# Partial sums joined ahead of the scan, a unit loop written out, and work handed from VectorE to ScalarE in a four-layer graph kernel

## What was changed

In the dense stages the two matmuls that joined the halves of the sums (`combine`) go. ScalarE copies the low sums only, VectorE adds them to the high and middle ones on all 128 partitions, the scan runs on 128 partitions, and the halves are joined by the matmul that turns the rows, against `two_eye` (two identity matrices, one above the other). In the node stages ScalarE multiplies by the node factors and makes the copies of the high and middle planes; VectorE keeps the two subtractions, with a lag of some groups, and some operations on parts of a group are joined into one on the whole group. In the second part of the last layer the loop over units is written out, ScalarE makes the copies of the keys (`qtwice`), the mask is read from its table without a copy, and the unit sums rotate over four PSUM banks in place of two. In the first part only semaphore names and counts change.

```diff
@@ -280,7 +279,7 @@
             nonlocal words
             words += n
             return RF[:, words - n:words]
-        sum_hm, sum_lo = region(512), region(512)
+        sum_parts, sum_lo = region(512), region(512)
         scan_t = [region(512) for _ in range(2)]
         scan_k = [region(512) for _ in range(2)]
         out_rows = [region(GB * D).rearrange("p (b f) -> p b f", f=D) for _ in range(2)]
...
@@ -738,8 +737,7 @@
                 n = g + l * DG
                 wait(e, "rows_scanned", n - 1)
                 gate(e)
-                e.dma_start(scan_k[u][0:D, :], keep_lin[bass.ds(g * (GB * P), GB * P)]
-                            .rearrange("(a n) -> a n", a=1).partition_broadcast(D)).then_inc(sem(f"keep_in{u}"), 16)
+                e.dma_start(scan_k[u], brow(keep_lin[bass.ds(g * (GB * P), GB * P)])).then_inc(sem(f"keep_in{u}"), 16)
                 for s, (h, a, nr) in enumerate(SLICES):
                     if isinstance(g, int) and g == 0 and s == BYTE_BUFS - 1:
                         wait(e, "planed", (l + 1) * NGROUPS)
...
@@ -756,20 +754,14 @@
 
         def dense_tensor(e, l):
 
-            def combine(n):
-                wait(e, "sums_out", n + 1)
-                wait(e, "rows_scanned", n)
-                gate(e)
-                e.matmul(bk[0][0:D, :], two_eye[:, :], sum_hm, start=True, stop=False, skip_group_check=True)
-                e.matmul(bk[0][0:D, :], two_eye[:, :], sum_lo, start=False, stop=True, skip_group_check=True)\
-                    .then_inc(sem("combined"), 1)
 
             def turn_rows(n, u):
                 wait(e, "rows_scanned", n + 1)
                 wait(e, "rows_out", n)
                 gate(e)
                 for k in range(GB):
-                    last = e.transpose(bk[1][:, k * D:(k + 1) * D], scan_t[u][0:D, k * P:(k + 1) * P], ident[0:D, 0:D])
+                    last = e.matmul(bk[1][:, k * D:(k + 1) * D], scan_t[u][:, k * P:(k + 1) * P], two_eye[:, :],
+                                    start=True, stop=True)
                 last.then_inc(sem("rows_turned"), 1)
 
             def high_mid(u, t, part):
...
@@ -802,12 +794,9 @@
                             last = high_mid(u, h * RH + a + c + 1, part[:, :, c + 1, :])
                     last.then_inc(sem("slice_used"), 1)
                     if not (isinstance(g, int) and g == 0):
-                        if s == 3:
-                            combine(n - 1)
-                        if s == 7:
+                        if s == 5:
                             turn_rows(n - 1, 1 - u)
             groups(e, group)
-            combine(l * DG + DG - 1)
             turn_rows(l * DG + DG - 1, (DG - 1) % 2)
 
         def dense_scalar(e, l):
...
@@ -819,12 +808,11 @@
                 e.activation(out_rows[u], bk[1][:, 0:GB * D].rearrange("p (b f) -> p b f", f=D), ACT.Copy)\
                     .then_inc(sem("rows_out"), 1)
 
-            def sums_out(n, u):
+            def lows_out(n, u):
                 wait(e, "slice_used", n * len(SLICES) + len(SLICES))
-                wait(e, "combined", n)
-                gate(e)
-                e.activation(sum_hm, tp[u][:, :], ACT.Copy)
-                e.activation(sum_lo, om[u][:, :], ACT.Copy).then_inc(sem("sums_out"), 1)
+                wait(e, "sums_out", n)
+                gate(e)
+                e.activation(sum_lo, om[u][:, :], ACT.Copy).then_inc(sem("lows_out"), 1)
 
             def group(g, u):
                 n = g + l * DG
...
@@ -847,21 +835,25 @@
                         .then_inc(sem("records_zeroed"), 16)
             e.wait_ge(sem("zero_tile"), 1)
             groups(e, group)
-            sums_out(l * DG + DG - 1, (DG - 1) % 2)
+            lows_out(l * DG + DG - 1, (DG - 1) % 2)
             rows_out(DG - 1, (DG - 1) % 2)
 
         def dense_vector(e, l, add_bias=None):
 
             def scan(g, u):
                 n = g + l * DG
-                wait(e, "combined", n + 1)
+                wait(e, "lows_out", n + 1)
+                wait(e, "rows_scanned", n)
+                gate(e)
+                e.tensor_tensor(sum_parts, tp[u][:, :], sum_lo, ALU.add).then_inc(sem("sums_out"), 1)
+                wait(e, "sums_out", n + 1)
+                gate(e)
                 wait(e, f"keep_in{u}", (g + u) * 8 + (l * 16 * (DG // 2 + 1 - u) + 16 * (1 - u)))
                 wait(e, "rows_turned", n - 1)
-                wait(e, "rows_scanned", n)
                 gate(e)
                 first = isinstance(g, int) and g == 0
-                e.tensor_tensor_scan(out=scan_t[u][0:D, :], data0=scan_k[u][0:D, :], data1=bk[0][0:D, :],
-                                     initial=0.0 if first else scan_t[1 - u][0:D, GB * P - 1:GB * P],
+                e.tensor_tensor_scan(out=scan_t[u], data0=scan_k[u], data1=sum_parts,
+                                     initial=0.0 if first else scan_t[1 - u][:, GB * P - 1:GB * P],
                                      op0=ALU.mult, op1=ALU.add).then_inc(sem("rows_scanned"), 1)
 
             def group(g, u):
@@ -871,7 +863,7 @@
                 for s in range(len(SLICES)):
                     if WIDENS[s] == "D":
                         widen(e, n, s)
-                    if s == 4 and not (isinstance(g, int) and g == 0):
+                    if s == 2 and not (isinstance(g, int) and g == 0):
                         scan(g - 1, 1 - u)
             groups(e, group)
             scan(DG - 1, (DG - 1) % 2)
...
@@ -960,6 +952,7 @@
         NF = len(FILLQ)
         fill_banks = (tp[0], tp[1], om[0])
         msg_banks = (om[1], bk[0], bk[1], mixed)
+        unit_banks = (bk[0], bk[1], om[0], om[1])
         assert K == 8 * len(fill_banks) + 1
 
 
...
@@ -1495,14 +1488,23 @@
             e.sem_inc(sem("degrees"), 1)
             e.wait_ge(sem("x_in"), 32)
 
-            def planes(g):
-
+
+            def rest_of_high(l, g):
                 ts = slice(g * NT, (g + 1) * NT)
-                h, rest, high, mid = H[:, ts, :], M[:, ts, :], hi_mid[:, ts, 0:D], hi_mid[:, ts, D:2 * D]
-                chain(e.tensor_copy(high, h))
-                chain(e.tensor_tensor(rest, h, high, ALU.subtract))
-                chain(e.tensor_copy(mid, rest))
-                e.tensor_tensor(low[:, ts, :], rest, mid, ALU.subtract).then_inc(sem("planed"), 1)
+                e.wait_ge(sem("highs"), l * NGROUPS + g + 1)
+                e.tensor_tensor(M[:, ts, :], H[:, ts, :], hi_mid[:, ts, 0:D], ALU.subtract).then_inc(sem("rests"), 1)
+
+            def low_plane(l, g):
+                ts = slice(g * NT, (g + 1) * NT)
+                e.wait_ge(sem("middles"), l * NGROUPS + g + 1)
+                e.tensor_tensor(low[:, ts, :], M[:, ts, :], hi_mid[:, ts, D:2 * D], ALU.subtract).then_inc(sem("planed"), 1)
+
+
+            def plane_steps(l, g, lag):
+                if 0 <= g - lag < NGROUPS:
+                    rest_of_high(l, g - lag)
+                if 0 <= g - lag - 1 < NGROUPS:
+                    low_plane(l, g - lag - 1)
 
             e.wait_ge(sem("rooted"), 2)
             chain(e.reciprocal(stat["nsrc"][:, :], stat["nsrc"][:, :]))
...
@@ -1519,27 +1521,25 @@
                 chain(e.tensor_tensor(m, m, xs, ALU.add))
                 chain(e.copy_predicated(xs, h.bitcast(i32), m))
                 norm_vector(e, chain, g)
-            for g in range(NGROUPS + 1):
+            for g in range(NGROUPS + 3):
+                plane_steps(0, g, 2)
                 if g < NGROUPS:
                     update0(g)
-                if g:
-
+                if 0 < g <= NGROUPS:
                     norm_rest(e, chain, 1, g - 1)
                     ts = slice((g - 1) * NT, g * NT)
-                    chain(e.tensor_tensor(H[:, ts, :], H[:, ts, :], bcast(stat["nsrc"][:, ts]), ALU.mult))
-                    planes(g - 1)
+                    e.tensor_tensor(H[:, ts, :], H[:, ts, :], bcast(stat["nsrc"][:, ts]), ALU.mult).then_inc(sem("normed"), 1)
             dense_vector(e, 0)
 
             def take_gcn(p, t, n):
-                h, xs = H[:, t, :], X[:, t, :]
-                chain(e.tensor_tensor(h, p, brow3(bias["gcn"][:, :], n), ALU.add))
+                return e.tensor_tensor(H[:, t, :], p, brow3(bias["gcn"][:, :], n), ALU.add)
+
+            def take_hop1(p, t, n):
+                return e.tensor_tensor(H[:, t, :], p, brow3(bias["hop1"][:, :], n), ALU.add)
+
+            def rest_gcn(h, xs):
                 chain(e.scalar_tensor_tensor(out=h, in0=h, scalar=0.01, in1=h, op0=ALU.mult, op1=ALU.max))
-                return e.tensor_tensor(xs, xs, h, ALU.add)
-
-            def take_hop1(p, t, n):
-                h = H[:, t, :]
-                chain(e.tensor_tensor(h, p, brow3(bias["hop1"][:, :], n), ALU.add))
-                return e.tensor_scalar(h, h, 0.0, None, ALU.max)
+                chain(e.tensor_tensor(xs, xs, h, ALU.add))
 
             def take_add(p, t, n):
                 xs = X[:, t, :]
...
@@ -1548,31 +1548,28 @@
             def add_bias(name):
```

(160 more changed lines are left out.)

## The program it belongs to

```python
def reference(x, src, dst, edge_weight, ...):
    edge_index = jnp.stack([src, dst])
    h = jnp.maximum(_layernorm(x), 0.0)
    x = x + _L0_gnn_ref(h, edge_index, ...)      # per edge: relu([x_i, x_j - x_i] @ W1 + b1) @ W2 + b2, segment_max over dst
    h = jnp.maximum(_layernorm(x), 0.0)
    x = x + _L1_gnn_ref(h, src, dst, W, b)       # leaky_relu(segment_sum((h * norm_src)[src], dst) * norm_dst @ W + b)
    h = jnp.maximum(_layernorm(x), 0.0)
    x = x + _L2_gnn_ref(h, ...)                  # twice: mean over in-edges, then [h, mean] @ W; relu between the two
    h = jnp.maximum(_layernorm(x), 0.0)
    x = x + _L3_gnn_ref(h, edge_index, edge_weight, ...)  # segment_sum over src of h[dst] * weight, two products
    return x
```

## Where the time went without the edit

| what | value |
| --- | --- |
| time before, median of 3 runs | 14158.59 us (14150.31 to 14168.72) |
| profiled execution: its own time, its span | 14180.07 us, 14178.3 us |
| TensorE busy | 7232.4 us, 51% of the span |
| VectorE (DVE) busy | 9168.8 us, 65% |
| ScalarE (ACT) busy | 5831.1 us, 41% |
| GpSimd (POOL) busy | 7818.9 us, 55% |

### Profiler output for the unedited kernel

One profiled execution on the slowest core, in us unless ns is written; L12 is line 12 of the kernel. 1 busy time (PEld: TensorE's weight loads), 2 busy tenths in 40 slices (PEclk: granted clock), 3 DMA queues, 4 the chain that ended last, 5 costly groups with the idle time before them and its releaser, 6 DMA issues. The chain is left out here.

```text
span 14178.3 us, 285510 instructions
## 1 busy us (share of the span) xinstructions
PE 7232.4 (51%) x96792; PEld 5249.9 (37%) x96792; DVE 9168.8 (65%) x18447; ACT 5831.1 (41%) x10200; POOL 7818.9 (55%) x7194
## 2 busy tenths in 40 slices
PE   2266666666666655996999999400000000000356
PEld 1255555555555543554555555300000000000355
DVE  5388888888888885335333433565666666666575
ACT  0144444444444444774776677322222222222000
POOL 5677777777777753110111111577777777777200
PEclk9866667666666667997999899655555555555676
DMA  7333333333333335884787688322222222221585
GB/s 311 130 116 113 110 118 112 114 115 110 113 116 110 116 105 151 256 253 142 246 258 227 189 252 258 101 65 63 65 65 65 65 65 62 65 62 60 178 255 179
DMA packets 1268462, 1969.50 MB, mean 139 GB/s; under 512 B 256937, under 2 KB 987918, under 8 KB 1262785
## 3 DMA queue, kind: packets, MB, share of 16 engines
q1 hardware_dynamic: 861601, 1047.59, 24.1%
q10 hardware_dynamic: 174288, 612.09, 11.6%
q0 software_dynamic: 231664, 297.80, 7.9%
HBM read 1155.02 MB, written 815.55 MB: 139 GB/s over the span
## 5 line engine op out<-in xcount | busy, mean ns | idle before, releaser
L633 POOL DMA_INDIRECT RF<-tab_edge_b,idx x3125 | 3546.5, 1135 | 1038.9 <-issue 947.5
L1187 POOL DMA_INDIRECT records<-RF,idx x3125 | 3150.1, 1008 | 986.9 <-issue 986.9
L686 DVE TENSOR_TENSOR HM<-iota_b,eqw 128x2048 bf16<-128x2048 bf16 x2000 | 2202.7, 1101 | 354.8 <-PE bk L1867 198.1
L1746 ACT ACTIVATE X<-bk 128x392 uint8<-128x392 f32 x4000 | 1782.0, 495 | 1566.4 <-PE bk L1867 1548.8
L1867 PE MATMUL bk<-HM 128*64 128x98 bf16 x32000 | 1577.9, 246 | 1319.7 <-ACT X L1746 660.5
L1867 PE MATMUL kp<-HM,ident_b 128*64 128x98 bf16 x6250 | 281.5, 283 | 3804.1 <-DVEq L1649 3804.1
L884 POOL DMA_INDIRECT agg<-RF,lastT x372 | 519.2, 1396 | 2983.8 <-ACT RF L819 2892.8
L777 PE MATMUL tp<-HM,RF 128*64 128x512 bf16 x12276 | 2107.9, 380 | 5.6 <-issue 4.2
L1867 PEld LDWEIGHTS bk<-HM 128*64 128x64 bf16 x32000 | 1235.3, 133 | 1665.4 <-issue 1582.9
L1867 PEld LDWEIGHTS kp<-HM,ident_b 128*64 128x64 bf16 x6250 | 261.5, 168 | 3825.0 <-issue 3825.0
L783 PE MATMUL om<-HM,RF 128*64 128x512 bf16 x6138 | 1429.5, 379 | 0.0
(11 more groups left out here) (364 smaller groups left out, 15278.6 us busy)
## 6 DMA issues: line engine op xcount, KB each, us to landing
dst_f<-counts SPq DMA_DIRECT2D x465, 512.0 KB, 4.4
RF<-first_rows SPq DMA_DIRECT2D x250, 800.0 KB
counts<-X ACTq DMA_DIRECT2D x250, 784.0 KB
records<-RF ACTq DMA_DIRECT2D x88, 1960.0 KB
RF<-records SPq DMA_DIRECT2D x220, 784.0 KB, 4.5
crow<-counts SPq DMA_DIRECT2D x279, 512.0 KB
first_rows<-RF ACTq DMA_DIRECT2D x25, 4000.0 KB, 49.4
edge_rows<-RF ACTq DMA_DIRECT2D x125, 800.0 KB, 7.9
```

The source lines that it names most:

```text
L633: e.indirect_dma_start(out=ring[:, r, j, :], out_offset=None, in_=table[:, :], in_offset=bass.IndirectOffsetOnAxis(ap=idx[:, r, j:j + 1], ...
L686: return e.tensor_tensor(to[:, 0:n, :].rearrange("p k (q h) -> p k q h", h=2), iota_b[:, 0:m].rearrange("p (q h) -> p q h", h=2).unsqueeze ...
L1187: e.indirect_dma_start(out=records[:, :], out_offset=bass.IndirectOffsetOnAxis(ap=idx2[:, r, j:j + 1], axis=0), in_=msgs[MSG_OF[r]][:, j, ...
L1746: e.activation(staged[u].rearrange("p (r k) -> p r k", k=P)[:, :, k:k + 4], bk[s % 2][:, 0:4 * TILES].rearrange("p (k r) -> p r k", k=4), ...
```

## A guess before measuring

TensorE was taken to bound the dense and hop stages, VectorE the GCN nodes, and transfers the units once VectorE's work shrank. Terms of -160, -43 and -115 us sum to -318 us, so 13,840 us, range 13,740 to 13,970.

## Timing with the edit

The kernel now needs 2.3% less time.

The changed kernel takes 13826.34 us, median of 4 runs (13811.56 to 13832.05), against 14161.65 us before (14150.31 to 14168.72): a ratio of 0.9765, 95% interval 0.9753 to 0.9776, or 335 us less. The forecast was 13,840 us. The total came out as forecast; the parts of it did not.

What follows compares the result with a forecast made beforehand.

Steps and rivals of the forecast that it cites:

- three terms: Gains that add: dense stages -160 us, node stages -43 us, units of the last layer's second part -115 us.
- smaller chain: Second part's units: VectorE keeps one comparison of 1.23 us and four scans of 0.28 us, about 2.4 us.
- the transfers' bound: Second part's units: transfers allow no less than 2.97 us a unit; 3.15 us taken, from 3.67, giving -115 us.
- the join's price and the turn's: Dense stages: four joining passes cost 1.72 us a group and go, turn still four matmuls; 93 groups, -160 us.
- The node stages: VectorE loses three 0.62 us operations a group in GCN, two before the first layer: -43 us; hop stages nothing.
- The feared side: Second part: instruction fetches or key copies behind stores stretch a unit to 4.7 us, ending near 14,180 us; chance slower 0.03.

## Afterwards

### Why the total came out as forecast and its terms did not

The forecast was 318 us less, in three terms; the timed kernel took 335 us less. Two terms were wrong by about 100 us each, in opposite directions: by the profiles the units of the last layer gave 227 us where 115 were forecast, and the dense stages 69 where 160 were. That the total fell 14 us from the forecast is luck: the two errors nearly cancel.

**The main cause: the written-out unit loop.** In the last layer's second part, 220 units of records are summed. With this whole part put back as it was (a rolled loop, the copies of keys and mask on VectorE, two PSUM banks) the changed kernel took 14040.1 us, 214 us more than 13826.34. With the loop written out, but both copies still on VectorE and two PSUM banks, it took 13851.37 us: 189 of the 214 us are the form of the loop. In the rolled loop VectorE waited 0.91 us a unit between its own instructions (99.4 us for 109 units); written out, it goes from one to the next, and the same work takes 2.76 in place of 3.66 us. The passage from one iteration, of four units, to the next is 0.11 us of the 0.91; which element of the rolled form makes the rest is open. So this stage did not go at the pace of its busiest engine's work: before, VectorE worked 285 of 400 us there, and no engine more. The forecast reached its smaller chain by counting the instructions that stay, about 2.4 us, which was right for the work, without seeing that almost all of the gain lay in the waits. That ScalarE copies the keys gives nothing: with that copy back on VectorE the kernel took 13822.61 us. The last 25 us belong to the mask copy and the four banks, which no run took apart.

**The step that failed in the units: the transfers' bound.** The forecast took the DMA engines' busy share, 0.81 of 3.67 us, for the work that the transfers hold, so no unit below 2.97 us, and set 3.15 us. Measured were 2.63 us, at a share of 1.03 and 359 GB/s, and 2.42 us at 388 GB/s in a run with half of the comparison left out and four store buffers in place of two. The bytes of a unit are the same; their busy time shrank with the pace. The busy share at 255 GB/s did not say how much more could move. The Trainium skill, "Perfetto Trace Analysis", section "Identifying the Most-Contended Engine", advises judging transfers by how far the memory bandwidth is used and not by occupancy, which 16 engines make misleading. The traces agree: from 255 to 388 GB/s the bytes a second rose by 52%, the share, from 0.81 to 1.06, by 31%.

**What sets the units' pace now.** VectorE's chain of 2.38 us and 0.25 us a unit of waiting for the store of two units ago, whose buffer the scan overwrites. A shorter chain alone made it worse: with half of the comparison left out the kernel took 13875.8 us, and VectorE waited 139 of 400 us for stores. With four store buffers in place of two that kernel took 13772.58 us, and those waits were gone. So the wait for stores is shown. That the stores land later is shown too: 3.6 us after their issue in the median, 2.2 before. Why they do is open; they are issued among more loads, but no run tested that.

**The step that failed in the dense stages: the join's price and the turn's.** These are the three sums over edges, where two matmuls that joined partial sums in each of 31 groups went, and the matmul that turns the rows took the joining over. The forecast took 1.72 us a group away and held the turn to be as dear as before: -160 us. The three stages lost 69 us, 0.75 us a group. First, the joining matmuls had cost 1.41 us, not 1.72: in the trace of the kernel before one dense matmul starts together with each of the last three of their four passes, which is worth 0.32 us. Second, the new turn costs 0.67 us a group more: an fp32 matmul with 128 rows leaves two records, four calls make eight, where a transpose of 64 rows left one; 1.13 us against 0.48. With the old transposes in place the dense stages were 62 us shorter and the kernel took 13750.56 us. The 1.41 and the 0.67 come from the lengths of the stages; the timelines alone give 1.40 and 0.65, and so the same 0.75 us a group. That TensorE sets the pace of these stages was right: it is busy 399 of 400 us after, 400 before.

**The node stages.** Forecast -43 us, measured -36 by the profiles. The GCN stage gave 27 us where 26 were forecast. The stage before the first dense one gave nothing in place of 17: VectorE waits there for GpSimd's gathers (30.6 us in 7 waits, 25.6 us in 2 before), which take 135 of its 186 us, and for ScalarE's copies (9.0 us). The first hop stage gave 9 us where none was forecast, the second none. No run tested these.

**The feared side.** Instructions fetched once each in the written-out loop, or key copies held up behind stores, would have had to add a microsecond to a unit. No such delay shows: the loads of instructions take 0.1% of the DMA engines' time in the unit window, and VectorE waits for keys 0.9 us in all after the first unit.

### What to carry to other kernels

In a loop of a few microseconds, add up the waits between one engine's own instructions before moving any of its work: here 0.91 us of 3.66 was waits of the rolled form, and taking the copy of the keys off the engine gave nothing once they were gone. A DMA busy share below one is no price of the transfers. Nor did the bandwidth reached before say what they allow: the most that the kernel before moved in any fortieth of its span, 311 GB/s, would have put a unit's 0.93 MB at 3.0 us. That 2.42 us are possible showed only in a run that took the other engines' work and waits out of the way. When a matmul is folded into another operation, count the records that the new operation leaves, and look in the timeline at what ran beside the old one.

### What the runs showed of the hardware that was not expected

- The busy time of the transfers of one unit fell from 2.97 us (share 0.81 of 3.67) to 2.68 us (1.03 of 2.60) and 2.56 us (1.06 of 2.415) as the pace rose, and the share of 16 engines can pass 1.
- The same VectorE instructions took 3.66 us a unit in a rolled loop and 2.76 us written out.
- Stores of 128 KB landed 2.2 us after their issue (median) beside transfers of 255 GB/s in all, 3.6 us at 359 and 4.9 us at 388 GB/s.
- Fp32 matmuls with 64 output columns, among bf16 ones of the same shape, cost 1.41 us a group where their four passes, one after the other, would be 1.72 us.
- The fp32 turn of four 128x128 blocks against 64 columns took 1.13 us, four transposes of 64x128 blocks 0.48 us.
- Halving an operation of VectorE (1.22 to 0.68 us) made the kernel 49 us slower, by waits for stores; two more store buffers turned that into 54 us faster than the changed kernel.
